# Prefetch hints for the closing branches of ScalarE's and VectorE's expert loops

## The chip, the cores and the metric

The kernel runs on one core of a Trainium2 chip. A core has five engines, each with its own instruction stream: TensorE (PE) multiplies matrices, VectorE (DVE) and ScalarE (ACT) work element by element, GpSimd (POOL) does slower elementwise work and scattered transfers, and SyncE (SP) issues transfers. They meet only through semaphores. The metric is the device time of one execution in microseconds (us), lower is better.

## What is computed

A graph layer on 1354 nodes of width 256 comes first; its result goes through a router and a mixture of experts. Only the second part touches the change:

```
gate_out = x @ gate_w + routing_bias
top_v, top_i = jax.lax.top_k(gate_out, K)                 # K = 4 of E = 16 experts
chosen = jax.nn.one_hot(top_i, E, dtype=x.dtype).sum(axis=-2)
weights = softmax(where(chosen > 0, gate_out, NEG)) * chosen
out = _swiglu(x, sw1, sw2, sw3)                           # shared expert, every token
for e in range(E):
    out = out + _swiglu(x, w1[e], w2[e], w3[e]) * weights[..., e:e + 1]
```

with `_swiglu(x, w1, w2, w3) = silu(x @ w1) * (x @ w2) @ w3` and a hidden width of 1365. All numbers are float32.

## The kernel before

**Numbers.** Each float32 operand of a large product is split into a high and a low part, and a product takes three matmuls: high by high, low by high, high by low.

**Tokens.** Tokens are handled in tiles of 128. The shared expert takes its own tokens in four blocks. The router then scatters every chosen token row into a list in memory, sorted by expert. An expert's rows are worked off in blocks: as many blocks of two tiles as needed ahead (the *inner blocks*, often none), and one *final block*, which comes in three kinds: two tiles (kind 1), three tiles (kind 0), or three tiles of which the last is half full (kind 2). How many inner blocks an expert has, and the kind of its final block, is known only at run time. Each engine reads it from a few packed words into registers.

**One block.** In `compute`, a block walks through 11 chunks of 128 hidden columns (the last of 88). For each chunk TensorE does the two up products (12 matmuls, line L1241, waits in `up`), ScalarE takes silu of the first (L662, tile `hid`), VectorE multiplies it with the second (L1032, `hid`), ScalarE and VectorE split the product into `hh` (L648) and `hl` (L1022), and TensorE does the down products two chunks later (L1252, L1256). TensorE may run two chunks ahead: from the third chunk on, `up` of chunk c waits for VectorE's product of chunk c-2 (`h_done`). A block begins on VectorE with a small copy (L1016, tile `meta`), and ends with the scaled result `ysb` (L1067).

**The program of one engine.** ScalarE, VectorE, GpSimd and TensorE each run loops over the experts; experts 1 to 15 are turns of the *outer loop*, and expert 16 is written out behind it. One turn on VectorE (ScalarE's is built the same) is, in the order in which the code stands: the loop's head (L1100), a branch on whether there are inner blocks (L1086), the inner loop with one block of two tiles (closing branch L1087), a move and a branch on the kind (L342, L1092), a second branch (L1093), the three final blocks one after the other (kind 2, kind 0, kind 1, each a whole copy of `compute`, each beginning with a register operation at L1079), and the tail with the addition and the closing branch (L1100 again). So a turn with no inner block jumps over the inner loop, then perhaps over one or two of the final blocks, and after a final block of kind 2 or 0 jumps to the tail. Counted in the built program, the outer loop is 324 instructions long on VectorE and 369 on ScalarE; the inner loop is 60 and 68. On ScalarE the corresponding lines are L736 (outer), L722 and L723 (inner), L728, L729 (kind), L715 (a block's first operation). The program counts no block by time: what orders the engines is the semaphores alone, and TensorE's and GpSimd's loops are not touched.

Of the kernel before, what the change touches and what calls it, by code (L numbers as in the profile page):

```python
# [28 lines left out]
def graph_attention_and_routed_experts(nc, x, adjT, w_sa, w_saT, w_gcn, a_cols, attn_cols,  # L29
# [9 lines left out]
    NEXP = NE + 1  # L39
# [37 lines left out]

    GROUPS = [(0, 6), (6, 9), (9, NT)]
    GROUP_ENDS = [b - 1 for _, b in GROUPS]
    ROUTE = {7: (0, 1), 8: (2, 3), 9: (4, 5)}  # L80

# [5 lines left out]
    with ExitStack() as ctx:  # L87
# [253 lines left out]
        def final_kind(eng, regs):  # L341
            return eng.snap(regs[1], min_val=0, max_val=2)  # L342

        def blocks_more(eng, regs):
            return eng.snap(regs[2], min_val=0, max_val=MAXB // 2)
# [197 lines left out]
        def _(act):  # L543
# [170 lines left out]
            def routed(size, nxt, regs=None, n=None):  # L714
                compute(act.snap(block_no, min_val=NSH, max_val=NSH + MAX_ROUTED // 2),  # L715
                        act.snap(tile_no, min_val=NT, max_val=NT + MAX_ROUTED - size), size, nxt, regs=regs, n=n)
                act.reg_add(block_no, block_no, 1)
                act.reg_add(tile_no, tile_no, size)

            def expert(nxt):  # L720
                more = blocks_more(act, regs)
                with act.If(more > 0):  # L722
                    with act.Fori(0, more):  # L723
                        routed(2, None)
                with act.Else():
                    pass
                kind_now = final_kind(act, regs)
                with act.If(kind_now != 1):  # L728
                    with act.If(kind_now > 1):  # L729
                        routed(WIDE, nxt, regs, NARROW)  # L730
                    with act.Else():
                        routed(WIDE, nxt, regs)
                with act.Else():
                    routed(2, nxt, regs)

            with act.Fori(1, NEXP - 1) as e:  # L736
                expert(e + 1)
            expert(None)

        @block.vector  # L740
        def _(dve):
# [336 lines left out]
            def routed(size, e, nxt, regs=None, n=None):  # L1078
                compute(dve.snap(block_no, min_val=NSH, max_val=NSH + MAX_ROUTED // 2),  # L1079
                        dve.snap(tile_no, min_val=NT, max_val=NT + MAX_ROUTED - size), size, e, nxt, regs=regs, n=n)  # L1080
                dve.reg_add(block_no, block_no, 1)
                dve.reg_add(tile_no, tile_no, size)

            def expert(e, nxt):
                more = blocks_more(dve, regs)
                with dve.If(more > 0):  # L1086
                    with dve.Fori(0, more):  # L1087
                        routed(2, e, None)
                with dve.Else():
                    pass  # L1090
                kind_now = final_kind(dve, regs)
                with dve.If(kind_now != 1):  # L1092
                    with dve.If(kind_now > 1):  # L1093
                        routed(WIDE, e, nxt, regs, NARROW)
                    with dve.Else():
                        routed(WIDE, e, nxt, regs)
                with dve.Else():
                    routed(2, e, nxt, regs)

            with dve.Fori(1, NEXP - 1) as e:  # L1100
                expert(e, e + 1)
            expert(NEXP - 1, None)

        @block.tensor
# [345 lines left out]
```

## Time and profile before

| | us |
|---|---|
| median of 3 runs | 1029.27 |
| lowest and highest run | 1026.43, 1030.04 |
| the profiled execution | 1036.1 |
| its span, first to last instruction | 1034.3 |

The profile is of one execution. It gives for every instruction its start, duration, source line and the idle time of its engine before it. A wait is put down to whatever released it; `issue` means that the profile shows nothing that was waited for, so that the engine's own instruction stream was late. Branches and register operations are not counted as busy time, but their records can be looked up by line, and carry the letter q behind the engine (DVEq). PEclk is the clock that TensorE was granted, as a share of full speed.

### The profile page before, as it was taken

The page shows a single profiled execution, that of the slowest core. Times are in us where ns is not written, and L with a number is a line of the kernel's source. Part 1 is how long each engine was busy: PE and PEld are TensorE (multiplying, and loading weights), DVE is VectorE, ACT ScalarE, POOL GpSimd, SP SyncE. Part 2 cuts the span into 40 slices and gives each one's busy share as a digit, 9 for nine tenths or more (in the row PEclk, how much of TensorE's full clock was granted, in tenths as well). Part 3 has the DMA queues.
Part 4 walks back from the last instruction along what each step waited for, and adds up shares of the span by engine and source line. Part 5 has one row for each costly group of instructions (what it writes and reads, how often), then busy time and mean ns, then how long its engine had stood idle before and what let it go on. Part 6 is the DMA issues. An engine that isn't in the chain of part 4 may idle for free. (4 is left out here: it accounts for less than half of the span.)

```text
span 1034.3 us, 19923 instructions
## 1 busy us (share of the span) xinstructions
PE 917.2 (89%) x6356; PEld 888.3 (86%) x6356; DVE 561.3 (54%) x1197; ACT 461.9 (45%) x927; POOL 290.3 (28%) x238
## 2 busy tenths in 40 slices
PE   4999998999999899959997799999589959899893
PEld 4888888999999899959996799999579959899893
DVE  5376688834474544536554565655256435545562
ACT  2564233433454533526453453635256435444541
POOL 4000220277031131152205413230531451342351
PEclk9999998999999999989998889999898988889997
DMA  9971214033161431355235643534455554554312
GB/s 348 286 188 53 70 45 164 34 124 104 33 182 38 123 77 26 90 136 143 63 90 124 165 139 83 135 84 103 123 145 145 143 133 130 143 136 125 72 28 69
DMA packets 63042, 120.06 MB, mean 116 GB/s; under 512 B 7072, under 2 KB 36136, under 8 KB 62832
## 3 DMA queue, kind: packets, MB, share of 16 engines
q1 hardware_dynamic: 42224, 94.75, 31.2%
q0 software_dynamic: 9968, 12.61, 7.2%
q10 hardware_dynamic: 10672, 11.09, 3.7%
q14 instruction: 160, 1.31, 0.5%
q8 instruction: 18, 0.29, 0.1%
HBM read 93.49 MB, written 26.32 MB: 116 GB/s over the span
## 5 line engine op out<-in xcount | busy, mean ns | idle before, releaser
L1241 PE MATMUL bank<-xTh,w_high 128*128 128x256 f32 (+4 forms) x1144 | 269.1, 318 | 83.6 <-DVE hid L1032 52.5
L451 POOL TENSOR_TENSOR w_low<-stage,w_high 128x768 fp32r<-128x768 f32 x72 | 126.0, 1759 | 516.1 <-DVE xTl L864 389.9
L1241 PEld LDWEIGHTS bank<-xTh,w_high 128*128 128x128 f32 (+1 forms) x1144 | 190.0, 197 | 90.8 <-DVE hid L1032 54.5
L1241 PE MATMUL bank<-xTh,w_low 128*128 128x256 f32 (+4 forms) x1144 | 259.8, 310 | 0.0
L1241 PE MATMUL bank<-xTl,w_high 128*128 128x256 f32 (+4 forms) x1144 | 257.5, 308 | 0.5 <-DVE xTl L864 0.5
L1022 DVE TENSOR_TENSOR hl<-hid,hh 128x256 fp32r<-128x256 f32 (+5 forms) x286 | 156.9, 548 | 172.4 <-ACT hh L648 172.2
L648 ACT ACTIVATE hh<-hid 128x256 fp32r<-128x256 f32 (+5 forms) x286 | 128.4, 449 | 244.9 <-PE bank L1256 131.6
L1241 PEld LDWEIGHTS bank<-xTh,w_low 128*128 128x128 f32 (+1 forms) x1144 | 195.0, 197 | 0.5
L1241 PEld LDWEIGHTS bank<-xTl,w_high 128*128 128x128 f32 (+1 forms) x1144 | 193.3, 196 | 1.3 <-DVE xTl L864 0.9
L1032 DVE TENSOR_TENSOR hid<-hid,bank 128x256 f32<-128x256 f32 (+5 forms) x286 | 131.6, 460 | 115.8 <-PE bank L1241 112.9
L662 ACT ACTIVATE hid<-bank 128x256 f32<-128x256 f32 (+5 forms) x286 | 118.3, 414 | 141.2 <-PE bank L1241 91.9
L1252 PE MATMUL bank<-w_low,hh 128*128 128x256 f32 (+1 forms) x682 | 178.8, 287 | 0.0
L1252 PE MATMUL bank<-w_high,hh 128*128 128x256 f32 (+1 forms) x682 | 176.5, 283 | 0.0
L1252 PEld LDWEIGHTS bank<-w_low,hh 128*128 128x128 f32 (+1 forms) x682 | 128.1, 188 | 1.1
L1256 PE MATMUL bank<-w_high,hl 128*128 128x256 f32 (+1 forms) x682 | 128.2, 283 | 0.5 <-DVE hl L1022 0.5
L587 ACT ACTIVATE w_high<-stage 128x768 fp32r<-128x768 f32 x149 | 123.2, 837 | 11.7 <-issue 11.7
L1252 PEld LDWEIGHTS bank<-w_high,hh 128*128 128x128 f32 (+1 forms) x682 | 127.9, 188 | 0.0
L504 POOL DMA_INDIRECT token_sums<-ysb,dest x51 | 80.1, 1571 | 158.4 <-DVE ysb L1067 106.3
L870 DVE TENSOR_TENSOR w_low<-stage,w_high 128x768 fp32r<-128x768 f32 x115 | 113.8, 990 | 0.1
L1256 PEld LDWEIGHTS bank<-w_high,hl 128*128 128x128 f32 (+1 forms) x682 | 99.7, 188 | 0.7 <-DVE hl L1022 0.7
L1016 DVE COPY meta<-xg 128x51 f32<-128x51 f32 x22 | 4.4, 202 | 107.5 <-issue 107.5
L479 POOL DMA_INDIRECT expert_inputs<-xn,slot_i x44 | 45.7, 1039 | 48.2 <-DVE xn L1006 35.1
(160 smaller groups left out, 706.2 us busy)
## 6 DMA issues: line engine op xcount, KB each, us to landing
stage<-in_w_ffn SPq DMA_DIRECT2D x170, 384.0 KB, 3.2
expert_inputs<-fill SPq DMA_DIRECT2D x19, 546.0 KB, 13.2
xg<-expert_inputs ACTq DMA_DIRECT2D x23, 409.5 KB, 4.2
adj_sb<-in_adjT SPq DMA_DIRECT2D x1, 7744.0 KB, 24.0
stage<-in_w_ffn SPq DMA_DIRECT2D x17, 304.0 KB, 2.9
out<-token_sums SPq DMA_DIRECT2D x1, 1354.0 KB, 6.0
token_sums<-ysb ACTq DMA_DIRECT2D x3, 384.0 KB, 3.2
token_sums<-ysb,dest POOLq DMA_INDIRECT x51, 4.1
```

The source lines that it names most:

```text
L451: pool.tensor_tensor(piece(WL, j), raw(e, j), piece(WH, j).bitcast(F32), ALU.subtract).then_inc(low_pool, 1)
L479: pool.indirect_dma_start(out=xs[:, :], out_offset=bass.IndirectOffsetOnAxis(ap=slot_i[0:r, k, n:n + 1], axis=0), in_=xn[0:r, n, :], in_of ...
L504: pool.indirect_dma_start(out=sums[:, :], out_offset=bass.IndirectOffsetOnAxis(ap=dest[:, q:q + 1], axis=0), in_=ysb[:, q, :], in_offset=N ...
L587: act.activation(piece(WH, j), raw(e, j), ACT.Copy).then_inc(high_act, 1)
L648: act.activation(hh[0:r, c % 2, 0:n], hid[0:r, c % 2, 0:n], ACT.Copy).then_inc(hh_ready, 1)
L662: act.activation(hid[0:r, c % 2, 0:n], ps[A_BANK[c % 2]][0:r, 0:n], ACT.Silu).then_inc(silu_done, 1)
L870: dve.tensor_tensor(piece(WL, j), raw(e, j), piece(WH, j).bitcast(F32), ALU.subtract)\
L1022: dve.tensor_tensor(hl[0:r, c % 2, 0:n], hid[0:r, c % 2, 0:n], hh[0:r, c % 2, 0:n].bitcast(F32), ALU.subtract).then_inc(hl_ready, 1)
L1032: dve.tensor_tensor(hid[0:r, c % 2, 0:n], hid[0:r, c % 2, 0:n], ps[B_BANK[c % 2]][0:r, 0:n], ALU.mult)\
L1241: last = pe.matmul(ps[bank[c % 2]][0:r, 0:n], w[:, o:o + r], x[:, k, 0:n], start=(s == 0), stop=(s == len(terms) - 1))
L1252: pe.matmul(ps[y][0:b - a, 0:D], hh[0:r, c % 2, a:b], w[0:r, o:o + D], start=(c == 0 and s == 0), stop=False)
L1256: last = pe.matmul(ps[y][0:b - a, 0:D], hl[0:r, c % 2, a:b], WH[0:r, o:o + D], start=False, stop=(c == NC - 1))
```

## The change

The outer loop and the inner loop of ScalarE, and both of VectorE, are written with another loop helper, which sets a prefetch hint as the first instruction of every turn. The hint names the branch that closes the loop and says that it will likely be taken. Everything else of the loops is as before: the same counter, the same closing comparison, the same bodies. There are six hints in the program: on each of the two engines one for the outer loop, one for the inner loop in it, and one for the inner loop of expert 16 behind it.

```diff
@@ ScalarE
-                    with act.Fori(0, more):
+                    with nc.Fori(0, more, engines=[act.engine], hint_back_edge=True):
                         routed(2, None)
...
-            with act.Fori(1, NEXP - 1) as e:
+            with nc.Fori(1, NEXP - 1, engines=[act.engine], hint_back_edge=True) as e:
                 expert(e + 1)
@@ VectorE
-                    with dve.Fori(0, more):
+                    with nc.Fori(0, more, engines=[dve.engine], hint_back_edge=True):
                         routed(2, e, None)
...
-            with dve.Fori(1, NEXP - 1) as e:
+            with nc.Fori(1, NEXP - 1, engines=[dve.engine], hint_back_edge=True) as e:
                 expert(e, e + 1)
```

On VectorE, at the head of the outer loop and of the inner loop in it (`meta` is the copy that begins a block, `ysb` the result that ends one; ISA is a fused register operation):

```order
 L1060 TENSOR_TENSOR ysb<-bank,xres 128x256 x2
 L1100 UNCONDITIONAL_BRANCH
+L1100 BRANCH_PREFETCH_HINT
 L1100 ISA
 L1086 COMPARE_AND_BRANCH
 L1087 UNCONDITIONAL_BRANCH
+L1087 BRANCH_PREFETCH_HINT
 L1079 ISA
 L1016 COPY meta<-xg 128x51
```

Nothing moved: one hint stands new at the head of each loop, and is passed once per turn. The outer head is the target of the closing branch at L1100, the inner head that of L1087.

On ScalarE, at the same two heads (`hid` is the first silu of the block):

```order
 L736 UNCONDITIONAL_BRANCH
+L736 BRANCH_PREFETCH_HINT
 L736 ISA
 L722 COMPARE_AND_BRANCH
 L723 UNCONDITIONAL_BRANCH
+L723 BRANCH_PREFETCH_HINT
 L715 ISA
 L662 ACTIVATE hid<-bank 128x256
```

Again only the two hints are new, and all code behind them stands one or two places later.

## Rows read from the trace of the kernel before

**Rows 1.** The page: span, and TensorE's busy time.
```profile
span 1034.3 us, 19923 instructions
PE 917.2 (89%) x6356; PEld 888.3 (86%) x6356; DVE 561.3 (54%) x1197; ACT 461.9 (45%) x927; POOL 290.3 (28%) x238
```

**Rows 2.** Waits: who waited for whom, total us, times, longest.
```profile
DVE meta L1016 <- issue: 107.5, 15, 12.1
...
PE bank L1241 <- DVE hid L1032: 52.5, 9, 10.1
...
PE bank L1241 <- issue: 30.1, 22, 5.2
```

**Rows 3.** Timeline of VectorE between turns 12 and 13: start, us, work [idle before].
```profile
885.58 0.21 DVE L1016 COPY meta<-xg 128x51 f32<-128x51 f32 x1 [9.00 <-issue]
```

**Rows 4.** Records by line, VectorE, 874 to 886: min/median/max ns, first and last start.
```profile
L1100 DVEq COMPARE_BRANCH  x1: 63/63/63, 875.6 to 875.6; - x1
L1100 DVEq FUSED_REGOPS  x1: 47/47/47, 878.7 to 878.7; - x1
...
L342 DVEq MOVE  x1: 36/36/36, 882.2 to 882.2; - x1
...
L1079 DVEq FUSED_REGOPS  x1: 40/40/40, 885.5 to 885.5; - x1
```

**Rows 5.** Timeline of TensorE: first matmuls after the long waits for VectorE.
```profile
459.39 0.58 PE L1241 MATMUL bank<-xTh,w_high 128*128 128x256 f32 x1 [10.05 <-DVE hid L1032]
...
592.58 0.58 PE L1241 MATMUL bank<-xTh,w_high 128*128 128x256 f32 x1 [4.43 <-DVE hid L1032]
...
776.86 0.58 PE L1241 MATMUL bank<-xTh,w_high 128*128 128x256 f32 x1 [4.53 <-DVE hid L1032]
...
851.33 0.58 PE L1241 MATMUL bank<-xTh,w_high 128*128 128x256 f32 x1 [10.07 <-DVE hid L1032]
886.24 0.58 PE L1241 MATMUL bank<-xTh,w_high 128*128 128x256 f32 x1 [4.10 <-DVE hid L1032]
959.46 0.69 PE L1241 MATMUL bank<-xTh,w_high 128*128 128x384 f32 x1 [2.78 <-DVE hid L1032]
```

**Rows 6.** Records of L1087, whole span, then 366 to 446.
```profile
L1087 DVEq COMPARE_BRANCH  x6: 49/52/69, 325.1 to 695.6; - x6
...
L1087 DVEq COMPARE_BRANCH  x2: 55/62/69, 388.5 to 413.1; - x2
```

**Rows 7.** Records of L1100 around the ends of turns 5, 9, 11 and 14.
```profile
L1100 DVEq COMPARE_BRANCH  x1: 56/56/56, 582.1 to 582.1; - x1
L1100 DVEq FUSED_REGOPS  x1: 47/47/47, 585.9 to 585.9; - x1
...
L1100 DVEq COMPARE_BRANCH  x1: 63/63/63, 766.2 to 766.2; - x1
L1100 DVEq FUSED_REGOPS  x1: 47/47/47, 769.5 to 769.5; - x1
...
L1100 DVEq COMPARE_BRANCH  x1: 56/56/56, 840.3 to 840.3; - x1
L1100 DVEq FUSED_REGOPS  x1: 47/47/47, 844.8 to 844.8; - x1
...
L1100 DVEq COMPARE_BRANCH  x1: 56/56/56, 951.5 to 951.5; - x1
L1100 DVEq FUSED_REGOPS  x1: 47/47/47, 955.3 to 955.3; - x1
```

**Rows 8.** The jump to the tail in turn 11, VectorE, 836 to 841.
```profile
L1093 DVEq COMPARE_BRANCH  x1: 47/47/47, 837.4 to 837.4; - x1
...
L1100 DVEq ALU_OP  x1: 40/40/40, 840.2 to 840.2; - x1
```

**Rows 9.** Windows of TensorE after 886.24: us, busy (matmuls), PEclk, DMA share, GB/s.
```profile
886.30:891.10 4.80, 4.80 (x22) 0.50 0.70 158
891.20:895.00 3.80, 3.80 (x34) 1.00 0.19 68
```

## The prediction, made before the changed kernel was run

> **What bounds the kernel now.** I read the page first: TensorE is busy 917.2 of 1034.3 us [rows 1], so in the expert loops the time is TensorE's own work plus the places where it stands still. The list of waits says which places those are [rows 2]. TensorE waited nine times, 52.5 us in total, for VectorE's product `hid`; and 22 times, 30.1 us, for its own instruction stream, which the change does not touch. The same list shows where VectorE is late from: it stood idle 107.5 us in 15 waits before `meta`, the first operation of a block, with nothing to wait for but its own instructions. ScalarE has less than half of that.
>
> One such place, read closely: between turns 12 and 13 VectorE starts `meta` at 885.58 after 9.00 us of idle time, so `ysb` ended at 876.6 [rows 3]. The records of its branches divide that gap [rows 4]. The closing branch of the outer loop runs at 875.6, and the first operation behind its target at 878.7: 3.1 us for a taken branch whose own record lasts 0.063 us. The jump over the inner loop lands at 882.2, 3.4 us later; the jump to the final block lands at 885.5, another 3.3 us. So a taken branch that leaves what the engine holds costs about 3 us, and a turn without inner blocks has three of them in a row. The reader is to see that the hint names only the first of the three.
>
> TensorE's side of the same place is a wait of 4.10 us that ends at 886.24, right behind VectorE's first product [rows 5]. It is less than the 9.00, because TensorE starts later and has two chunks to do first. And it has an echo: for the 4.8 us after that wait TensorE was granted 0.50 of its clock (1.2 GHz), and did 22 matmuls where the 3.8 us that follow, at 2.4 GHz, hold 34 [rows 9]. 22 matmuls are 4.80 us at the one and 22 x 3.80 / 34 = 2.46 us at the other: the wait costs 2.3 us more than its own length.
>
> **Which turns the hint can reach.** TensorE's waits in order end at 459.39 (before turn 3), two more before turns 5 and 9, and at 592.58, 776.86, 851.33, 886.24 and 959.46 before turns 6, 10, 12, 13 and 15 [rows 5]; the ninth is under a microsecond and I leave it out. An inner loop ran in turns 1, 2, 4, 7 and 8: its closing branch has six records, the last at 695.6, two of them in turn 2 [rows 6]. In these turns the inner loop's hint is set after the outer one and before the outer closing branch. Whether an engine keeps two hints, no row shows. I bound it from both sides. If it keeps one, the outer branch of turns 2, 4 and 8 runs unhinted, and the waits before turns 3, 5 and 9 stay. If it keeps both, these three gain too. I take the first, because the nearest rows show an engine that holds little: code passed in the same turn is no longer there when it is jumped to. That leaves five waits, before turns 6, 10, 12, 13 and 15.
>
> **The sum.** What the closing branch costs on VectorE before each of them, from branch record to the head's record: turn 6, 585.9 - 582.1 = 3.8 us; turn 10, 769.5 - 766.2 = 3.3; turn 12, 844.8 - 840.3 = 4.5; turn 15, 955.3 - 951.5 = 3.8 [rows 7]; turn 13, 3.1 [rows 4]. A branch to code that is held shows 0.1 us (branch record 0.06 and the start of the next), and the hint itself, which no row shows, I price like a fused register operation, 0.05 us [rows 4], bounded by 0 and 0.1. So each saves 0.2 less: 3.6, 3.1, 4.3, 3.6, 2.9 us. ScalarE gains about as much at its own closing branch, and needs to: but its first `hid` stood ready microseconds before VectorE began in four of these five, so VectorE alone sets TensorE's wait. Only before turn 15 are both close, and there both are hinted.
>
> - Turns 6, 10 and 13. The final block of the turn before was the last in the code, so the engine ran into the tail from above, long before the closing branch, and a fetch asked for at any point of the turn has time to arrive. TensorE gets 3.6 of its 4.43, 3.1 of its 4.53, 2.9 of its 4.10: 9.6 us. What is late next is the same VectorE, now by 0.8 to 1.4 us, through the two jumps that stay.
> - The clock's echo of these three. A rest of 0.8 to 1.4 us may or may not still pull the clock down; bounds 0 and 2.3 each, and I take 2.3, since such a rest is no longer than the 1.4 us for which TensorE waits for its own instructions on average anyway (30.1 / 22 [rows 2]). 6.9 us.
> - Turns 12 and 15. Turn 11 ended in a jump to the tail that took 840.2 - 837.4 = 2.8 us itself [rows 8], and the closing branch follows at once; turn 14 ended in a jump too, one that was cheap. If a hint is acted on only where the engine comes near the hinted branch, there is no time left; if it is acted on anywhere in the turn, all is saved. Bounds: 0, and 4.3 + 2.8 (TensorE's wait of 2.78 is all that there is to take). I take the middle, 3.6 us.
> - Eight or more turns now pass one or two hints for nothing. Where TensorE waits on VectorE (turns 3, 5, 9) that is some 0.1 us each: minus 0.3.
>
> Together 9.6 + 6.9 + 3.6 - 0.3 = 19.8, say 20 us. Against the profiled execution's own 1036.1 that is 1016; the profiled execution is 6.8 us above the median of the runs, so against the median 1029.3 it is **1009 us**. The gain should stay: TensorE showed no wait for weights or for GpSimd in the loops, so what it starts earlier it also ends earlier.
>
> **A rule against it.** The row shows 3.1 us for the taken closing branch, as said. The Trainium skill, page "Runtime: NRT & Kernel Launch", section "Instruction fetch mechanics", agrees that a taken branch out of the held window forces a fetch before execution can go on; it adds that prefetching is purely sequential. By that rule a hint would have nothing to steer, and the sum would be 0 instead of 20 us. That is the first rival.
>
> **The rivals.**
>
> *The hint does nothing.* Every closing branch still shows 3 to 4.5 us. For it: in the trace nothing but landing at code, or running into it, ever made it present. Against: a fetch of about 3 us has a whole turn of 25 us or more to hide in, which is all that it needs. 1029 us, with the price of the hints 1030.
>
> *The hint reaches more.* Both hints are kept: the waits before turns 3, 5 and 9 lose the closing branch's cost too, about 3.6 us each, so 10.8 more, and with turns 12 and 15 in full (3.5 more, and 1.6 of clock behind turn 15) the time is 1009 - 16 = 993 us. A variant is that prefetching the head also leaves the next piece of code in place, so that the 3.4 us jump over the inner loop goes too; then it is near 980.
>
> *Slower, by the hint's own fetch.* The outer hint is set at the loop's head, exactly where the engine next needs the piece of code behind the inner loop, which takes 3.4 us to come after landing [rows 4]. If setting the hint starts a transfer of the head, code the engine already stands in, that transfer goes ahead of the needed one, and by the time of the closing branch the head has been pushed out again. Then the jump over the inner loop takes one fetch more, about 3.1 us, in every turn that skips the inner loop, and TensorE waits on VectorE in seven of them (3, 5, 6, 9, 10, 12, 13): 7 x 3.1 = 22 us, 1051 us. It decides as soon as the extra delay at the jump is greater than what the closing branch saves; at equal size they cancel. Speaking against it: the transfer would be of code that is present, which a prefetcher would see.
>
> **How the numbers follow.** The forecast's case, hint works for turns without inner blocks, full or partly: 0.5; its own range is 1003 (turns 12 and 15 in full, and their clock) to 1020 (9.6 us of idle time alone). More than that: 0.17 (both hints kept 0.1, further code kept 0.07). Nothing: 0.2, within 1027 to 1031. Slower: 0.13. To hold 8 in 10 the range reaches from 993 to 1031; left out are the slower case and the deepest gain. A difference of 0.5% is about what a measurement of this kernel can tell from none: faster by more than that 0.67, within it 0.21, slower 0.12.
>
> **What would show it.** In the changed kernel's profile the record at the outer head follows the closing branch by 0.1 to 0.3 us on VectorE at the ends of turns 5, 9 and 12, and still by 3 to 4 us at the ends of turns 1, 2, 4, 7 and 8. The idle time before `meta` falls from 107.5 to some 80 us, TensorE's waits for `hid` from 52.5 to about 39, the longest still 10 us, before turn 3. PEclk shows no 0.5 stretch behind the waits before turns 6, 10 and 13. I am wrong if closing branches stay at 3 us; if they shrink and the next jump grows by as much; or if TensorE waits less and the clock drops as before, in which case 13 us is the gain and not 20.

## The result, and the profile after

| | before | after |
|---|---|---|
| median of 4 runs, us | 1029.65 | 985.77 |
| lowest and highest run | 1026.43, 1031.36 | 984.43, 986.6 |
| span of the profiled execution | 1034.3 | 984.8 |
| mean granted TensorE clock | 0.942 | 0.968 |

The ratio is 0.957, with a 95% interval of 0.954 to 0.960. The prediction was 1009 us, in a range of 993 to 1031: the direction was right, the gain twice as large as forecast, and the time 7 us below the range.

The page and the list of waits of the changed kernel (who waited for whom, total us, times, longest), the counterpart of [rows 1, 2]:

```profile
span 984.8 us, 19965 instructions
...
PE 900.8 (91%) x6356; PEld 872.0 (89%) x6356; DVE 565.9 (57%) x1197; ACT 461.4 (47%) x927; POOL 294.3 (30%) x238
```

```profile
PE bank L1241 <- issue: 30.8, 22, 5.7
DVE meta L1016 <- issue: 26.0, 13, 8.7
...
PE bank L1241 <- DVE hid L1032: 17.6, 4, 6.3
```

VectorE's idle time before a block fell from 107.5 to 26.0 us, TensorE's waits for it from 52.5 to 17.6. Those 34.9 us are one part of the 49.5 by which the span shrank. The other is TensorE's own busy time, 16.4 us less for the same 6356 matmuls, because the clock fell less often: the mean granted share rose from 0.942 to 0.968. The two add up to 51.3; TensorE's other waits took 1.8 us of it back. TensorE's waits for its own instructions stayed, 30.1 and 30.8. (The profiled execution of before was 6.8 us slower than its median, so the spans differ by more than the medians, 43.9 us.)

Between turns 12 and 13, the place of [rows 3, 4], the timeline and the branch records of VectorE now read (records: min/median/max ns, first and last start):

```profile
839.99 0.87 DVE L1067 TENSOR_SCALAR ysb<-bank,wcol 128x256 f32<-128x256 f32 x2
841.14 0.20 DVE L1016 COPY meta<-xg 128x51 f32<-128x51 f32 x1 [0.29 <-issue]
```

```profile
L1100 DVEq COMPARE_BRANCH  x1: 69/69/69, 839.9 to 839.9; - x1
L1100 DVEq BRANCH_PREFETCH_HINT  x1: 39/39/39, 840.2 to 840.2; - x1
L1100 DVEq FUSED_REGOPS  x1: 47/47/47, 840.3 to 840.3; - x1
...
L342 DVEq MOVE  x1: 36/36/36, 840.7 to 840.7; - x1
...
L1079 DVEq FUSED_REGOPS  x1: 47/47/47, 841.0 to 841.0; - x1
```

This is what the prediction did not see coming. The closing branch lands in 0.3 us, as it said. But the jump over the inner loop takes 0.4 us, where it took 3.4, and the jump to the final block 0.3, where it took 3.3. No hint names these two. Idle time before `meta` went from 9.00 to 0.29 us, not to some 6.

TensorE's long waits are down to three (the timeline's first matmul behind each), before turns 3, 5 and 9, the turns without an inner block that follow one with; those before turns 6, 10, 12, 13 and 15 [rows 5] are gone altogether:

```profile
456.21 0.80 PE L1241 MATMUL bank<-xTh,w_high 128*128 128x256 f32 x2 [4.98 <-DVE hid L1032]
...
554.72 0.58 PE L1241 MATMUL bank<-xTh,w_high 128*128 128x256 f32 x1 [6.30 <-DVE hid L1032]
...
727.57 0.80 PE L1241 MATMUL bank<-xTh,w_high 128*128 128x256 f32 x2 [5.76 <-DVE hid L1032]
```

Before turn 5 VectorE is the late one. Before turns 3 and 9 it no longer is: its closing branch and its jump over the inner loop land in 0.3 and 0.6 us there (the third jump still takes 2.7 and 2.4), and it then stands at `hid` until ScalarE has come through its own late branches. In the list of waits, and before turn 9:

```profile
DVE hid L1032 <- ACT hid L662: 9.5, 2, 5.6
```

```profile
726.61 0.38 ACT L662 ACTIVATE hid<-bank 128x256 f32<-128x256 f32 x1 [8.98 <-issue]
...
727.09 0.42 DVE L1032 TENSOR_TENSOR hid<-hid,bank 128x256 f32<-128x256 f32 x1 [5.55 <-ACT hid L662]
```

One more line of the two pages points at why all three jumps became cheap. The core's instruction streams come through their own DMA queue (packets, MB, share of 16 engines). Before:

```profile
q14 instruction: 160, 1.31, 0.5%
```

After:

```profile
q14 instruction: 57, 0.46, 0.2%
```

A hint that fetches the loop's head earlier would not change how much is fetched. Here two thirds of the fetching is gone. The experiments follow from that.

### The profile page after: what moved, and what is told of

Read it like the earlier page. It is cut to its first block and busy times, and to the rows that moved or that the text cites. A ratio compares the mean times of both kernels' runs of the same rounds, so it can differ in the third digit from the quotient of the medians.

```text
span 984.8 us, 19965 instructions
## 1 busy us (share of the span) xinstructions
PE 900.8 (91%) x6356; PEld 872.0 (89%) x6356; DVE 565.9 (57%) x1197; ACT 461.4 (47%) x927; POOL 294.3 (30%) x238
## 5 line engine op out<-in xcount | busy, mean ns | idle before, releaser
L1241 PE MATMUL bank<-xTh,w_high 128*128 128x256 f32 (+4 forms) x1144 | 262.3, 311 | 49.5 <-issue 30.8
L451 POOL TENSOR_TENSOR w_low<-stage,w_high 128x768 fp32r<-128x768 f32 x72 | 128.7, 1796 | 456.1 <-DVE xTl L864 318.4
L1022 DVE TENSOR_TENSOR hl<-hid,hh 128x256 fp32r<-128x256 f32 (+5 forms) x286 | 161.1, 563 | 166.9 <-ACT hh L648 166.8
L1241 PE MATMUL bank<-xTh,w_low 128*128 128x256 f32 (+4 forms) x1144 | 254.6, 304 | 0.0
L1241 PE MATMUL bank<-xTl,w_high 128*128 128x256 f32 (+4 forms) x1144 | 253.0, 303 | 0.5 <-DVE xTl L864 0.5
L1241 PEld LDWEIGHTS bank<-xTh,w_high 128*128 128x128 f32 (+1 forms) x1144 | 184.3, 192 | 55.7 <-issue 35.3
L1241 PEld LDWEIGHTS bank<-xTh,w_low 128*128 128x128 f32 (+1 forms) x1144 | 189.5, 192 | 0.5
L1241 PEld LDWEIGHTS bank<-xTl,w_high 128*128 128x128 f32 (+1 forms) x1144 | 188.5, 191 | 1.3 <-DVE xTl L864 0.9
L870 DVE TENSOR_TENSOR w_low<-stage,w_high 128x768 fp32r<-128x768 f32 x115 | 116.2, 1011 | 0.1
L1215 PE MATMUL bank<-node,e_sb 128*128 128x257 f32 x242 | 53.1, 379 | 0.0
```

What stands on the lines that cost most here:

```text
L451: pool.tensor_tensor(piece(WL, j), raw(e, j), piece(WH, j).bitcast(F32), ALU.subtract).then_inc(low_pool, 1)
L870: dve.tensor_tensor(piece(WL, j), raw(e, j), piece(WH, j).bitcast(F32), ALU.subtract)\
L1022: dve.tensor_tensor(hl[0:r, c % 2, 0:n], hid[0:r, c % 2, 0:n], hh[0:r, c % 2, 0:n].bitcast(F32), ALU.subtract).then_inc(hl_ready, 1)
L1215: last = pe.matmul(ps[i % 3][:, 0:D + 1], e_sb[:, n, i * P:(i + 1) * P], node[:, n, :], start=(n == 0), stop=(n == NT - 1))
L1241: last = pe.matmul(ps[bank[c % 2]][0:r, 0:n], w[:, o:o + r], x[:, k, 0:n], start=(s == 0), stop=(s == len(terms) - 1))
```

## Experiments

In each diff only VectorE's side is shown where ScalarE's is the same.

### Which hints: outer alone, inner alone, one engine alone

The first kernel hints only the outer loops of both engines, the second only the inner ones:

```diff
-            with dve.Fori(1, NEXP - 1) as e:
+            with nc.Fori(1, NEXP - 1, engines=[dve.engine], hint_back_edge=True) as e:
...
-                    with dve.Fori(0, more):
+                    with nc.Fori(0, more, engines=[dve.engine], hint_back_edge=True):
```

The third kernel has the outer hint on VectorE alone, the fourth on ScalarE alone.

> Only the two outer loops carry a hint, the inner loops none. Theory A (an engine keeps one hint; the inner loop's displaces the outer's, and the outer closing branch of turns with inner blocks then misses): without inner hints the three TensorE waits of 5.0, 6.3 and 5.8 us that are left before turns 3, 5 and 9 shrink below 1 us each, with up to 2.5 us of clock behind each: 965 to 972 us, against 985.8 for the change. Theory B (the hints do not touch each other; those turns are late because the inner loop's own passage displaces code): 984 to 988 us, the three waits as in the change.

Measured: 973.02 us, ratio to before 0.945 (0.941 to 0.948). Two of the four hinted loops alone are 13 us better than all four. In the waits and in the queue's row:

```profile
PE bank L1256 <- DVE hl L1022: 8.2, 4, 3.2
...
PE bank L1241 <- DVE hid L1032: 0.8, 1, 0.8
```

```profile
q14 instruction: 20, 0.16, 0.1%
```

The three waits that the change had left are gone, as theory A says, and instruction packets are down to 20. After the end of turn 4, the closing branch was at 544.7 and the head reached at 548.2 in the changed kernel; here it lands at once:

```profile
L1100 DVEq COMPARE_BRANCH  x1: 69/69/69, 537.2 to 537.2; - x1
L1100 DVEq BRANCH_PREFETCH_HINT  x1: 39/39/39, 537.5 to 537.5; - x1
```

The time is 1 us above the expected 965 to 972, and the first row says what was not reckoned with: TensorE meets a new wait of up to 3.2 us, late in the block, for `hl`. Ahead of that `hl` in VectorE's stream stands the copy of `dest`, which waits 5.9 us for the previous scatter to memory:

```profile
561.08 0.17 DVE L1049 CAST dest<-meta 128x3 uint32<-128x3 f32 x1 [5.90 <-DMA token_sums<-ysb,dest]
...
561.74 0.50 PE L1256 MATMUL bank<-w_high,hl 128*128 128x256 f32 x2 [3.19 <-DVE hl L1022]
```

> Only the two inner loops carry a hint. Inner loops have run for the last time at 695 us, so both theories expect the 3 to 4.5 us at every outer closing branch to be back: A and B 1028 to 1031 us. If the inner hint alone did part of the gain, it would be below 1020.

Measured: 1024.62 us, 0.995 (0.993 to 0.998). Nearly all of the loss is back, as both theories say, but 5 us of gain remain that neither expected; expectation missed. TensorE's waits for `hid` are 42.2 us instead of 52.5. The missing ones are before turns 3 and 9, about 5 us where they were 10.05 and 9.4. On VectorE the outer closing branches of turns 1, 2 and 8 land at once (0.3 us) although nothing hints them, those of turns 4 and 7 do not (3.7 and 3.4), and on ScalarE none does (2.9 to 4.2). Turn 2 on VectorE:

```profile
L1100 DVEq COMPARE_BRANCH  x1: 63/63/63, 446.2 to 446.2; - x1
L1100 DVEq FUSED_REGOPS  x1: 47/47/47, 446.5 to 446.5; - x1
```

So a hint on one loop changed what a branch of another loop finds. That fits a hint that holds back other fetching. It fits a hint that brings its own target as well, since the two heads stand only a few instructions apart and so most likely in one piece of code. This run does not tell them apart.

> The outer hint on VectorE alone. If VectorE alone set TensorE's waits, this gives nearly all of the outer hints' gain: 968 to 980 us. If ScalarE is next behind it (its idle time before the first hid of a block is 23 to 48 us in total), TensorE's waits for VectorE stay at some 1 to 4 us in the turns that skip the inner loop, released through ScalarE: 985 to 1005 us.

Measured: 987.81 us, 0.960 (0.956 to 0.964): the lower end of the second case. VectorE is clean, and now stands at `hid` until ScalarE has jumped. After turn 11:

```profile
811.59 0.38 ACT L662 ACTIVATE hid<-bank 128x256 f32<-128x256 f32 x1 [6.92 <-issue]
812.07 0.42 DVE L1032 TENSOR_TENSOR hid<-hid,bank 128x256 f32<-128x256 f32 x1 [5.70 <-ACT hid L662]
...
812.55 0.80 PE L1241 MATMUL bank<-xTh,w_high 128*128 128x256 f32 x2 [4.16 <-DVE hid L1032]
```

TensorE's wait is still put down to VectorE, which is only the last link. Read one row up, it is ScalarE.

> The outer hint on ScalarE alone. VectorE still stands idle 9 to 12 us before a block in the turns that skip the inner loop, and TensorE waits for it as before: 1026 to 1031 us by every theory in which VectorE is the later one. Below 1020 would mean that ScalarE's lateness costs by itself.

Measured: 1030.45 us, 1.000 (0.997 to 1.002), as expected. ScalarE's hint is worth nothing alone and 14.8 us (987.81 to 973.02) once VectorE's is there.

### Which hint counts: the outer one set behind the inner loop

All four loops keep their hint as in the change, but the outer one is set after the inner loop, ahead of the branch on the kind:

```diff
-                kind_now = final_kind(dve, regs)
+                where.append(dve.mark_branch_hint_location()); kind_now = final_kind(dve, regs)
...
-            with nc.Fori(1, NEXP - 1, engines=[dve.engine], hint_back_edge=True) as e:
+            with loop_hinted_late(nc, dve, 1, NEXP - 1) as (e, where):
...
+        eng.br_lt(registers, end, on_true=head, on_false=out).branch_hint(where[0])
```

> As the changed kernel, with hints for all four loops, but the hint for the outer closing branch is set behind the inner loop and ahead of the branch on the kind, not at the head. Theory A (the last hint set is the one kept, so the inner one displaces the outer): nothing displaces it now; outer closing branches at 0.2 us in all turns, those with inner blocks too, and 970 to 978 us, as with outer hints alone (973.0). Theory B (a passage through a hinted inner loop itself spoils the turn): TensorE still waits 5 to 6 us before turns 3, 5 and 9, and 983 to 988 us.

Measured: 973.92 us, 0.946 (0.942 to 0.950), the same as with outer hints alone. TensorE's waits for `hid` are 1.3 us. Theory B falls: a turn may pass through a hinted inner loop without harm, if the outer hint is set after it. This is theory A's case: an engine follows one hint, and the inner loop's ended the outer one's. Whether it does so when it is set, or when the branch that it names has run, no run tells.

### Fetching early, or keeping: the loop's place in memory

The next kernel has no hint at all. It only tells the loader at which slot of a block of instruction memory each outer loop begins.

```diff
-            with dve.Fori(1, NEXP - 1) as e:
+            with nc.Fori(1, NEXP - 1, engines=[dve.engine], head_slot={dve.engine: 0}) as e:
```

> No hint anywhere; instead the outer loop's head is loaded at the start of a piece of the instruction memory on ScalarE and VectorE, so that each loop body (369 and 324 instructions) covers one piece fewer. Theory R (the loop nearly fits what the engine holds; what pushes its head out is the fetch ahead of the piece behind the loop's end, and the hint's gain is that this fetch no longer happens): with a piece of 128 instructions and room for four, the body covers three, the fetch ahead takes the fourth, and nothing is pushed out: closing branches at 0.1 to 0.3 us, instruction packets near 20, 970 to 978 us. Theory P (the gain is that the hint fetches the head in time, alignment has nothing to do with it): closing branches at 3 to 4.5 us as before, 1022 to 1034 us.

Measured: 974.75 us, 0.946 (0.942 to 0.951). Without any hint there is the gain of the outer hints alone (973.02), more than the change had. Theory P, on which my prediction rested, gave 1022 to 1034. The waits and the queue:

```profile
PE bank L1256 <- DVE hl L1022: 8.8, 5, 3.6
...
PE bank L1241 <- DVE hid L1032: 1.0, 2, 0.8
```

```profile
q14 instruction: 22, 0.18, 0.1%
```

Could the hints, too, have helped only by moving the code to a better place? No: in the changed kernel, whose head does not move during a run, VectorE's closing branch lands in 0.3 us after every turn without inner blocks (but the last, which takes none), and takes 3.6 and 3.4 us at the ends of turns 4 and 7.

The same kernel with other slots tests how much is kept:

```diff
-            with nc.Fori(1, NEXP - 1, engines=[dve.engine], head_slot={dve.engine: 0}) as e:
+            with nc.Fori(1, NEXP - 1, engines=[dve.engine], head_slot={dve.engine: 64}) as e:
```

> No hint; the outer loops' heads are loaded 64 instructions into a piece instead of at its start. If a piece is 128 instructions and the loop stays resident only when it covers three of them (theory R's reading of the run at slot 0: 974.8 us), then VectorE (64 + 324 = 388) and ScalarE (64 + 369 = 433) both cover four, and the closing branches cost 3 to 4.5 us again: 1022 to 1034 us. If instead anything else of that kernel gave the gain (the way it enters the loop, the moved code), it stays at 970 to 980 us.

Measured: 1037.95 us, 1.011 (1.007 to 1.015), 4 us above the expected band: worse than the kernel before. Instruction packets are back, and the closing branches cost more than ever: at the end of turn 9 VectorE's closing branch ran at 767.1 and the head came at 771.9.

```profile
q14 instruction: 163, 1.34, 0.5%
```

```profile
L1100 DVEq COMPARE_BRANCH  x1: 63/63/63, 767.1 to 767.1; - x1
L1100 DVEq FUSED_REGOPS  x1: 47/47/47, 771.9 to 771.9; - x1
```

The 4 us are not taken apart. TensorE waits 15 times for `hid`, 65.2 us, where before had 9. VectorE's jump over the inner loop is cheap here (0.2 us in every turn), but ScalarE now misses at that jump (2.2 to 3.6 us, where it took 0.2 before), and its idle time before `hid` is 70.5 us where it was 47.8.

> No hint; heads 32 instructions into a piece. By the same count VectorE (32 + 324 = 356, under 384) covers three pieces and lands in 0.3 us everywhere, ScalarE (32 + 369 = 401) covers four and pays 2.4 to 4.4 us at its closing branch: the same state as with the outer hint on VectorE alone (987.8 us), so 982 to 994 us. If the limit lies elsewhere, both are clean (970 to 980) or both pay (1022 to 1034).

Measured: 990.87 us, 0.963 (0.959 to 0.967). The two engines part, as the count of pieces says. Around the end of turn 10, first VectorE, then ScalarE, in one execution:

```profile
L1100 DVEq COMPARE_BRANCH  x1: 56/56/56, 772.5 to 772.5; - x1
L1100 DVEq FUSED_REGOPS  x1: 47/47/47, 772.8 to 772.8; - x1
```

```profile
L736 ACTq COMPARE_BRANCH  x1: 50/50/50, 771.2 to 771.2; - x1
L736 ACTq FUSED_REGOPS  x1: 43/43/43, 774.9 to 774.9; - x1
```

Heads at slots 0, 32 and 64 put VectorE's last instruction at 324, 356 and 388 and ScalarE's at 369, 401 and 433. Clean are 324, 356, 369; not clean are 388, 401, 433. If one limit holds for both engines, it lies between 369 (ScalarE's) and 388 (VectorE's), and three pieces of 128 are 384. Here the Trainium skill ("Runtime: NRT & Kernel Launch", section "Instruction fetch mechanics") differs: it gives these engines pieces of 256 instructions, two of them. By that, with the slots counted from the start of such a piece, none of these loops would fit differently at slot 0 and at slot 64, since all six ends lie in the second piece. The measurement decides: 974.8 against 1038.0 us. Whether the smaller piece is the chip's or a setting on the machine that ran this is not shown.

> Heads at the start of a piece and outer hints on both engines. If the hint and the alignment are two ways to the same end (the loop stays resident), there is nothing left for the second one: 970 to 977 us, as with either alone (973.0, 974.8). Below 968 would mean that each leaves a part to the other.

Measured: 976.79 us, 0.950 (0.946 to 0.953). The gains of hint and alignment do not add to each other; they are two ways to the same end.

### Does the hint fetch at all: a loop too long to be kept

Some 190 waits that are already met are put between VectorE's inner loop and its final block, so that a turn passes through more code than can be kept (384 are written, 192 stand in the records); the outer hint is on VectorE alone.

```diff
+                for _ in range(384):
+                    dve.wait_ge(counts_ready, 1)
                 kind_now = final_kind(dve, regs)
```

> The outer hint on VectorE alone, and some 190 waits that are already met (no work) between the inner loop and the final block, so that a turn passes through more code than the engine holds. Theory P: the closing branch still lands in 0.2 us, since the head is fetched for it, while the jump over the inner loop takes about 3 us again. Theory R in its strict form (the hint only keeps, it fetches nothing): closing branches at 3 to 4 us in turns without inner blocks. Either way the time itself is longer than the unpadded one by what the waits take, and only its distance to the padded kernel without a hint counts: 3 us or more per turn that TensorE waits on by P, near 0 by strict R.

> The same padding on VectorE without any hint, to stand beside the hinted one. Both theories: closing branches at 3 to 4.5 us and the jump over the inner loop at about 3 us, in every turn without inner blocks; 5 to 12 us per such turn above the kernel before, so some 1050 to 1150 us.

Measured, one run each: 1316.66 us with the hint, 1333.28 without. Both are far slower than I had set down for the plain one (1050 to 1150), a miss: passing the 192 waits takes 19.1 us a turn. What counts is the difference, 16.6 us (of one run each, so without an interval), and the records. At the end of turn 5, with the hint, the closing branch lands in 0.6 us:

```profile
L1102 DVEq COMPARE_BRANCH  x1: 75/75/75, 669.7 to 669.7; - x1
L1102 DVEq BRANCH_PREFETCH_HINT  x1: 44/44/44, 670.3 to 670.3; - x1
...
L1092 DVEq EVENT_SEMAPHORE  x16: 21/50/50, 673.5 to 674.9; - x16
```

Without it, in 3.4:

```profile
L1102 DVEq COMPARE_BRANCH  x1: 56/56/56, 670.5 to 670.5; - x1
L1102 DVEq FUSED_REGOPS  x1: 47/47/47, 673.9 to 673.9; - x1
```

The first record behind the inner loop (L1092) comes 3.1 us after the head all the same. So strict R falls as well: when the head cannot be kept, the hint does bring it, and then it saves what the prediction had priced, some 2.8 us at the first of the three jumps, while the other two stay. That is so in ten turns (0.5 to 0.6 us). In the four that end in the long jump to the tail, from the first final block over the two others (turns 1, 2, 8 and 11), it brings the head late, 2.4 to 2.7 us. At the end of turn 8 of the hinted kernel the branch runs at 875.6 and the head comes at 878.1:

```profile
L1102 DVEq COMPARE_BRANCH  x1: 75/75/75, 875.6 to 875.6; - x1
L1102 DVEq BRANCH_PREFETCH_HINT  x1: 50/50/50, 878.1 to 878.1; - x1
```

## Why the prediction was wrong

- **What bounds the kernel.** Right in the main. The waits of TensorE, their cause in VectorE's late branches, and the echo in the clock were the places where the time went. "VectorE alone sets TensorE's wait" held for the kernel before (ScalarE's hint alone is worth 0 us); with VectorE's branches mended, ScalarE is next, for 14.8 us.
- **"The hint names only the first of the three", and "what is late next is the same VectorE, through the two jumps that stay".** This step failed, and it is the cause of the miss. It priced a branch's target as something to be fetched, sooner or later, so that only the first of three fetches could be hidden: 3.1 us of the 9.00 before turn 13. Measured were 0.3, 0.4 and 0.3 us for the three jumps, and 0.29 us of idle time. The runs showed a body that all but fits in what the engine keeps: put at slot 0 it needs no hint, and at slot 64 it misses again. How the misses come about is inferred: the loop covers one piece too many, fetching ahead behind the loop's end pushes out the head, and each landing pushes out the next piece. That the hint stops it is seen in the packets, 20 with outer hints alone against 160, and none from turn 2 to the end of turn 15 (375 to 927 us). The mechanism that I assumed exists, but only in the loop made too long.
- **The five waits.** Forecast were 9.6 us of the 13.06 before turns 6, 10 and 13, and 3.6 of the 12.85 before turns 12 and 15. All of it went, 25.9 us, because VectorE was early by three jumps and not by one, and ScalarE with it. That is 12.7 us more than forecast; turns 3 and 9 gave another 8.7, and the clock 9.5 more than its term. The doubt about turn 11's jump to the tail was sound for code that must be fetched, as the long loop shows (2.4 us at the head there). Here the tail itself had stayed.
- **Turns 3, 5 and 9.** I took it that the inner loop's hint displaces the outer one, and the runs bear it out: outer hints alone, or a late outer hint, are 12 to 13 us faster than the change. The sign "still by 3 to 4 us at the ends of turns 1, 2, 4, 7 and 8" came true on ScalarE (2.7 to 3.8), but on VectorE, for which it was said, at turns 4 and 7 only. So "the waits before turns 3, 5 and 9 stay" was right for turn 5 alone (6.24 and 6.30). Before turns 3 and 9 they were cut by half and by more than a third, from 10.05 and 9.41 to 4.98 and 5.76, with ScalarE as the late one; inner hints alone do about that (5.11 and 4.84).
- **The clock.** The forecast had 6.9 us for three waits. TensorE's busy time fell by 16.4. The term was right in kind and too small, because it was tied to three waits; more waits went, and went entirely. Its reason does not hold: that a rest no longer than TensorE's waits for its own instructions leaves the clock alone. In the changed kernel such waits of 1.6 to 2.1 us, ending at 481.71, 580.43, 608.04 and 778.77, are each followed at once by 3.4 us at 0.50, while others as long are not.
- **The rivals.** "Does nothing", which by the Trainium skill ("Runtime: NRT & Kernel Launch", section "Instruction fetch mechanics") would follow from purely sequential prefetching: refuted by the change itself and, for fetching, by the long loop, 0.6 against 3.4 us. "Slower, by its own fetch": refuted, landings and the jumps behind them got faster, and the hint's record takes 0.04 us. "Also leaves the next piece in place, near 980" came nearest in time and in what it said of the jump over the inner loop. It had been given 0.07 and left outside the range, and it was thought of as a variant in which both hints are kept, which they are not. The trace of before held a sign for it that I did not read: turns that repeat the same code fetched 160 packets, and I took the three misses in a row as three fetches to be hidden rather than as one loop that just fails to fit.

## What to carry to other kernels

When every taken branch of a loop costs about 3 us, first ask whether the body nearly fits in what the engine keeps of its instructions: count the instructions from head to tail and look at where the head lies. If it nearly fits, the outer closing branch's hint, or a head moved to the start of a piece, removes all the misses and not one; if it is too long, a hint is worth at most one landing per turn. Set one hint per engine, on the outermost loop, and none on a short inner loop inside it (or set the outer one again behind it): here 973 against 986 us. Treat the engines that feed each other together, since ScalarE's hint was worth 0 us alone and 15 beside VectorE's.

## What the runs showed of the hardware that I had not expected

- In this kernel, a loop whose last instruction lies within 369 places of the start of the piece that holds its head is not fetched again (at slot 0, 22 packets in the whole run, none between 376 and 928 us); at 388 and beyond its closing branch misses in every turn. That fits pieces of 128 instructions, three for the loop and one for what is fetched ahead. The size and the number of pieces are inferred from these six ends and were not measured by themselves.
- A hint changes more than its own branch. With it the unaligned loop stayed resident from turn 2 on: 20 packets in the whole run. How the engine decides what not to fetch while a hint stands is open. That an inner loop's hint leaves VectorE's outer branch free in turns 1, 2 and 8, those that end in the long jump to the tail, but not in turns 4 and 7, and ScalarE's in none, is seen in the records and not explained by a run of its own.
- Moving a head by 64 instructions, with no other change, is worth 63 us (974.8 to 1038.0) of 1030. An edit ahead of a loop moves its head too, and may do that unseen. So a small edit's effect on such a kernel should be checked against the idle time before the loop's first instruction.
- The hint's record takes 0.04 to 0.05 us, and a taken branch to kept code 0.2 to 0.4 us until the next record.
